# Sparse layer attention: turning three units behind, values for two groups at once, products back batch by batch

## The edit

The weights are turned (transposed) three units behind the scores and multiplied four units behind, with four buffers for weights, maxima and sums in place of three. The values of an even group and the odd one after it are projected together, 128 columns wide, in two steps of the group before the even one; an odd group has six projections. The packed weights are laid out to fit. The products back are made batch by batch, every second step, six steps after the second unit of a batch, from a ring of three buffers of one batch each in place of two buffers of a whole group.

```diff
@@ -136,7 +136,7 @@
         "g_l0f": np.ascontiguousarray(np.concatenate([
             g[f + "wq"].reshape(2, P, 8, 256).transpose(2, 1, 0, 3).reshape(8, P, 512),
             np.tile(g[f + "wk"].reshape(2, P, 8, 1, 64), (1, 1, 1, 2, 1)).transpose(2, 1, 0, 3, 4).reshape(8, P, 256),
-            g[f + "wv"].reshape(2, P, 8, 64).transpose(2, 1, 0, 3).reshape(8, P, 128),
+            np.repeat(g[f + "wv"].reshape(2, P, 4, 128).transpose(2, 1, 0, 3).reshape(4, P, 256), 2, 0),
             g[f + "wo"].reshape(8, 2, P, 256).transpose(0, 2, 1, 3).reshape(8, P, 512)], 2)),
 
         "e_l0f": np.ascontiguousarray(np.concatenate([
@@ -1566,16 +1566,23 @@
 
     def a_of(n):
         g, i = n // 8 + 1, n % 8
-        return [(g, i)] if i < 7 and g < NG else []
+        return [(g, i)] if g < NG and (i < 6 or g % 2 == 0) else []
+
+    def nth(g, i):
+
+        return 7 * g + g % 2 + i + 1
+
+    def all_of(g):
+        return nth(g, 5 if g % 2 else 7)
 
     def o_of(n):
-        g, i = (n - 11) // 8, (n - 11) % 8
-        return [(g, i)] if i < 4 and 0 <= g < NG else []
-
-    STEPS = range(-8, N + 11)
+        u = n - 6
+        return [(u // 8, u % 8 // 2)] if u % 2 and 0 <= u < N else []
+
+    STEPS = range(-8, N + 6)
     uses, place = [], {}
     for n in STEPS:
-        uses += [("A", g, i) for g, i in a_of(n)] + scan.uses(n) + ([("V", n - 3, 0)] if 0 <= n - 3 < N else []) + [("O", g, i) for g, i in o_of(n)]
+        uses += [("A", g, i) for g, i in a_of(n)] + scan.uses(n) + ([("V", n - 4, 0)] if 0 <= n - 4 < N else []) + [("O", g, i) for g, i in o_of(n)]
     for i, u in enumerate(uses):
         place[u] = i
 
@@ -1593,19 +1600,19 @@
             return taken(a + 1)
         if kind == "O":
             return added(4 * a + i + 1)
-        if i == 6:
-            return v_sb(a + 1)
+        if i >= 6:
+            return v_sb(a + i - 5)
         return k_sb(2 * a + i // 3 + 1) if i % 3 == 2 else q_sb(4 * a + i // 3 * 2 + i % 3 + 1)
 
     with ExitStack() as cx:
         sb = k.buffers(cx, "l0f_")
-        slab, out_w = sb("slab", [P, 2, 896]), sb("out_w", [P, 2, 512])
+        slab, out_w = sb("slab", [P, 2, 1024]), sb("out_w", [P, 2, 512])
         wh, wl = sb("slab_h", [P, 2, 768], F32R), sb("slab_l", [P, 2, 768], F32R)
         xh, xl = sb("xTh", [P, 2, TOK], F32R), sb("xTl", [P, 2, TOK], F32R)
-        qT, kT, vt = sb("qT", [P, 2, 2, TOK]), sb("kT", [P, 2, TOK]), sb("v", [P, 2, NT, hd])
-        oT, pr, pT = sb("oT", [P, 2, 2, TOK]), sb("probs", [P, 3, 2, 384]), sb("probsT", [P, 2, 2, 384])
+        qT, kT, vt = sb("qT", [P, 2, 2, TOK]), sb("kT", [P, 2, TOK]), sb("v", [P, 2, NT, 2 * hd])
+        oT, pr, pT = sb("oT", [P, 3, 2, S]), sb("probs", [P, 4, 2, 384]), sb("probsT", [P, 2, 2, 384])
         scan.prepare(cx)
-        neg, tot = sb("neg", [P, 3, 2, 2]), sb("tot", [P, 3, 2, 2])
+        neg, tot = sb("neg", [P, 4, 2, 2]), sb("tot", [P, 4, 2, 2])
 
         def at_pe():
             def project(g, i):
@@ -1625,10 +1632,10 @@
                     for j, (w, x, c) in enumerate(terms):
                         last = pe.matmul(bank, w[:, g % 2, at + c * n + off:at + c * n + off + P], x[:, c, r], start=j == 0, stop=j == 5)
                 else:
-                    w = slab[:, g % 2, 768:896].rearrange("p (c n) -> p c n", c=2)
-                    for t in range(NT):
+                    w, t0 = slab[:, 0, 768:1024].rearrange("p (c n) -> p c n", c=2), 4 * (i - 6)
+                    for t in range(4):
                         for c in range(2):
-                            last = pe.matmul(bank[:, t * hd:(t + 1) * hd], xT[:, c, t * P:(t + 1) * P], w[:, c, :], start=c == 0, stop=c == 1)
+                            last = pe.matmul(bank[:, t * P:(t + 1) * P], xT[:, c, (t0 + t) * P:(t0 + t + 1) * P], w[:, c, :], start=c == 0, stop=c == 1)
                 last.then_inc(*proj.tick())
 
             def score(u):
@@ -1657,7 +1664,7 @@
                     pe.wait_ge(*t_dve(u))
                 for a in range(2):
                     for c in range(3):
-                        last = pe.transpose(ps[:, 4 + a, c * P:(c + 1) * P], pr[:, u % 3, a, c * P:(c + 1) * P], k.ident)
+                        last = pe.transpose(ps[:, 4 + a, c * P:(c + 1) * P], pr[:, u % 4, a, c * P:(c + 1) * P], k.ident)
                 last.then_inc(*turned.tick())
 
             def weigh(u):
@@ -1665,11 +1672,11 @@
                 bank = ring("V", u, 0)
                 pe.wait_ge(*t_act(u + 1))
                 pe.wait_ge(*t_dve(u + 1))
-                pe.wait_ge(*v_sb(g + 1))
+                pe.wait_ge(*v_sb(2 * (g // 2) + 2))
                 pe.wait_ge(*ring_free("V", u, 0))
                 for kt in range(2):
                     for a in range(2):
-                        last = pe.matmul(bank[64 * a:64 * a + 64, kt * P:S], vt[:, g % 2, 2 * b + kt, :], pT[:, u % 2, a, kt * S:kt * S + S - kt * P],
+                        last = pe.matmul(bank[64 * a:64 * a + 64, kt * P:S], vt[:, g // 2 % 2, 2 * b + kt, g % 2 * hd:(g % 2 + 1) * hd], pT[:, u % 2, a, kt * S:kt * S + S - kt * P],
                                          start=kt == 0, stop=kt == 1, tile_position=(0, 64 * a))
                 last.then_inc(*product.tick())
 
@@ -1677,11 +1684,11 @@
                 bank = ring("O", g, i)
                 if i == 0:
                     pe.wait_ge(*out_in[g % 2](g // 2 + 1))
-                    pe.wait_ge(*taken(8 * g + 8))
+                pe.wait_ge(*taken(8 * g + 2 * i + 2))
                 pe.wait_ge(*ring_free("O", g, i))
                 for t in range(2):
                     for c in range(2):
-                        last = pe.matmul(bank[:, t * D:(t + 1) * D], oT[:, g % 2, c, (2 * i + t) * P:(2 * i + t + 1) * P], out_w[:, g % 2, c * D:(c + 1) * D],
+                        last = pe.matmul(bank[:, t * D:(t + 1) * D], oT[:, (4 * g + i) % 3, c, t * P:(t + 1) * P], out_w[:, g % 2, c * D:(c + 1) * D],
                                          start=c == 0, stop=c == 1)
                 last.then_inc(*out_ps.tick())
 
@@ -1692,36 +1699,36 @@
                     project(g, i)
                 for u in scan.uses(n):
                     scan.pe_step(n, ring(*u), ring_free(*u))
-                if 0 <= n - 2 < N:
-                    turn(n - 2)
                 if 0 <= n - 3 < N:
-                    weigh(n - 3)
+                    turn(n - 3)
+                if 0 <= n - 4 < N:
+                    weigh(n - 4)
                 for g, i in o_of(n):
                     project_back(g, i)
 
         def at_act():
             def exponent(u):
                 act.wait_ge(*peaked(u + 1))
-                if u >= 3:
-                    act.wait_ge(*turned(u - 2))
+                if u >= 4:
+                    act.wait_ge(*turned(u - 3))
                 for a in range(2):
                     for qt in range(2):
                         r = slice(0, P) if qt == 0 else slice(P, 384)
-                        last = act.activation(pr[:, u % 3, a, r], ps[:, 2 * (u % 2) + a, r], ACT.Exp, scale=scale,
-                                              bias=neg[:, u % 3, qt, a:a + 1], accum_out=tot[:, u % 3, qt, a:a + 1])
+                        last = act.activation(pr[:, u % 4, a, r], ps[:, 2 * (u % 2) + a, r], ACT.Exp, scale=scale,
+                                              bias=neg[:, u % 4, qt, a:a + 1], accum_out=tot[:, u % 4, qt, a:a + 1])
                 last.then_inc(*weighed.tick())
 
             def take(g, i):
-                act.wait_ge(*proj(7 * g + i + 1))
+                act.wait_ge(*proj(nth(g, i)))
                 bank = ring("A", g, i)
                 if i < 6:
                     if i == 0 and g >= 2:
                         act.wait_ge(*scored(8 * (g - 1)))
                     act.copy(qT[:, g % 2, i % 3, i // 3 * HALF:(i // 3 + 1) * HALF], bank).then_inc(*q_sb.tick())
                 else:
-                    if g >= 2:
-                        act.wait_ge(*product(8 * (g - 1)))
-                    act.copy(vt[:, g % 2].rearrange("p t d -> p (t d)"), bank).then_inc(*v_sb.tick())
+                    if g >= 4:
+                        act.wait_ge(*product(8 * (g - 2)))
+                    act.copy(vt[:, g // 2 % 2, 4 * (i - 6):4 * (i - 5), :].rearrange("p t d -> p (t d)"), bank).then_inc(*v_sb.tick())
 
             def take_turned(u):
                 act.wait_ge(*turned(u + 1))
@@ -1732,14 +1739,14 @@
             def take_out(u):
                 g, b, p = split(u)
                 act.wait_ge(*product(u + 1))
-                if u % 8 == 0 and g >= 2:
-                    act.wait_ge(*out_ps(4 * (g - 1)))
-                act.copy(oT[:, g % 2, p, b * S:(b + 1) * S], ring("V", u, 0)[:, 0:S]).then_inc(*taken.tick())
+                if p == 0 and u >= 6:
+                    act.wait_ge(*out_ps(u // 2 - 2))
+                act.copy(oT[:, u // 2 % 3, p, :], ring("V", u, 0)[:, 0:S]).then_inc(*taken.tick())
 
             def high(g):
                 act.wait_ge(*slab_in[g % 2](g // 2 + 1))
```

(33 more changed lines are left out.)

## The program it belongs to

```python
# xT: the normed input, 4 batches x 256 tokens, 256 channels; hd = 64
for g in range(8):                       # groups
    q = x @ wq[:, 256*g:256*g+256]       # four query heads
    k = x @ wk[:, 64*g:64*g+64]
    v = x @ wv[:, 64*g:64*g+64]
    for b in range(4):
        for head in range(4):
            s = q[b, head] @ k[b].T / sqrt(64) + causal_mask
            o[b, head] = softmax(s) @ v[b]
    h += o.reshape(4, 256, 256) @ wo[256*g:256*g+256]
```

## Baseline

| what | value |
|---|---|
| time, median of 3 runs | 2540.37 us (2539.63 to 2540.49) |
| the profiled execution | 2542.22 us, span 2541.0 us |
| TensorE busy | 2101.2 us, 83% of the span |
| VectorE busy | 1547.9 us, 61% |
| ScalarE busy | 1086.8 us, 43% |
| GpSimd busy | 1076.2 us, 42% |
| the scaling of weights on GpSimd (L1839) | first at 389.1 us, last begins at 736.7 us |

### Its profile

How to read it: one execution, slowest core, us unless ns; L and a number is a source line. 1 busy time by engine, 2 the same in 40 slices (tenths; PEclk the granted TensorE clock), 3 DMA queues, 4 the chain that set the end, 5 groups by cost and what they waited for, 6 DMA issues and landing times. The chain is left out here.

```text
span 2541.0 us, 35784 instructions
## 1 busy us (share of the span) xinstructions
PE 2101.2 (83%) x12933; PEld 1447.7 (57%) x12994; DVE 1547.9 (61%) x2880; ACT 1086.8 (43%) x2193; POOL 1076.2 (42%) x1101
## 2 busy tenths in 40 slices
PE   5666769999984999969757888878999988898777
PEld 2333346666763999954424445545777765555445
DVE  6878755554445777757785555544556545456546
ACT  3245626455442445535172354532444434432443
POOL 2766717545546767756443233331233222232000
PEclk8766689999996999989868898988999999989788
DMA  4222210000004555521001000010000000012000
GB/s 145 68 60 60 60 42 20 12 24 13 10 1 157 182 188 184 176 78 60 33 17 39 3 3 3 3 74 36 1 1 1 1 1 2 17 57 110 2 2 17
DMA packets 49870, 124.55 MB, mean 49 GB/s; under 512 B 5632, under 2 KB 18432, under 8 KB 47520
## 3 DMA queue, kind: packets, MB, share of 16 engines
q1 hardware_dynamic: 48160, 118.07, 14.4%
q0 software_dynamic: 1536, 4.20, 0.5%
HBM read 105.07 MB, written 16.12 MB: 48 GB/s over the span
## 5 line engine op out<-in xcount | busy, mean ns | idle before, releaser
L1839 POOL TENSOR_SCALAR l0f_probs<-l0f_probs,l0f_tot 128x128 f32<-128x128 f32 (+1 forms) x256 | 202.4, 811 | 141.2 <-DVE l0f_tot L1786 140.5
L236 PE MATMUL ps<-kb 128*128 128x512 bf16 x493 | 141.8, 431 | 61.6 <-PEq L239 47.8
L3197 POOL TENSOR_TENSOR l2x_probs<-l2x_probs,l2x_rc 128x512 f32<-128x512 f32 x64 | 66.6, 1041 | 256.6 <-DVE l2x_rc L3098 256.6
L1308 DVE TENSOR_REDUCE l2a_a_max<-ps 128x6 f32<-128x768 f32 x128 | 119.4, 954 | 87.5 <-PE ps L1160 86.9
L1364 POOL TENSOR_SCALAR_AFFINE_SELECT l2a_a_probs<-l2a_a_probs 128x256 f32<-128x256 f32 (+1 forms) x192 | 88.6, 486 | 172.7 <-ACT l2a_a_probs L1270 150.8
L2056 PE MATMUL ps<-l0f_xh,l0f_wh 128*128 128x256 f32 x480 | 146.0, 304 | 0.1
L2173 POOL TENSOR_TENSOR l0f_wl<-l0f_raw,l0f_wh 128x1024 fp32r<-128x1024 f32 x60 | 142.2, 2393 | 0.0
L1710 ACT ACTIVATE l0f_probs<-ps,l0f_neg 128x128 f32<-128x128 f32 (+1 forms) x256 | 104.6, 425 | 87.0 <-DVE l0f_neg L1776 87.0
L2058 PE MATMUL ps<-l0f_xh,l0f_wl 128*128 128x256 f32 x480 | 136.1, 284 | 0.0
L2057 PE MATMUL ps<-l0f_xl,l0f_wh 128*128 128x256 f32 x480 | 136.1, 284 | 0.0
L3038 ACT ACTIVATE l2x_probs<-ps,l2x_neg,l2x_rs 128x256 f32<-128x256 f32 x128 | 71.1, 559 | 146.8 <-DVE l2x_neg L3088 146.7
(11 more groups left out here) (722 smaller groups left out, 5819.1 us busy)
## 6 DMA issues: line engine op xcount, KB each, us to landing
l0f_raw<-in_e_l0f SPq DMA_DIRECT2D x60, 512.0 KB, 4.0
l0x_bc<-scratch_bc SPq DMA_DIRECT2D x32, 512.0 KB, 4.7
l0f_raw_d<-in_e_l0f SPq DMA_DIRECT2D x60, 256.0 KB, 3.3
scratch_rows<-zero SPq DMA_DIRECT2D x1, 3840.0 KB, 19.0
l0f_xb<-scratch_rows SPq DMA_DIRECT2D x15, 256.0 KB, 3.1
scratch_results<-l0f_yb SPq DMA_DIRECT2D x15, 256.0 KB, 2.3
l0f_slab<-in_g_l0f SPq DMA_DIRECT2D x8, 448.0 KB, 3.5
l2f_ew<-in_e_l2f SPq DMA_DIRECT2D x8, 384.0 KB, 3.0
```

The lines of the kernel that those rows point to most:

```text
L236: self.pe.matmul(bank, self.identb, self.kb[:, 0:512], start=True, stop=True)
L1308: dve.tensor_reduce(M[:, 2 * half:2 * half + 2, j, :], src.rearrange("p a (c n) -> p a c n", c=NB_), AX.X, ALU.max).then_inc(*unit_max.tick())
L1839: last = pool.tensor_scalar(pr[:, u % 3, a, r], pr[:, u % 3, a, r], tot[:, u % 3, qt, a:a + 1], None, ALU.mult)
```

## Measured

The edit saved 0.93% of the run time.

The changed kernel takes 2515.47 us, the median of four runs (2513.59 to 2527.62), against 2540.43 us for the kernel before in the same comparison. The ratio is 0.9907, with a 95% interval of 0.9886 to 0.9927: about 24 us off, with room from 18 to 29.

The account below looks back on a forecast made before the run. The prediction took TensorE's in-order queue to bound the kernel where the change acts. Its terms, 14 + 8 + 5 = 27 us, took 2540.4 to about 2513 us, 8 times in 10 between 2503 and 2525.

Parts of the forecast that it names:

- The bound: From about 390 to 750 us, TensorE's in-order queue bounds the kernel; its pauses are transposes waiting for weights scaled by GpSimd.
- The values, 14 us: TensorE's value projection: 128-column records at 120 to 130 ns, two groups in 3.8 to 4.2 us, removing 13 to 15 us.
- The longer lag, 8 us: Transposes' waits for scaled weights: turning three units behind removes 11 us, less about 3 for new waits in short steps.
- The products back, 5 us: End of the stage: three of the last group's four products back run while the chain drains, worth 5 us.
- The other side: Shared two-bank ring: TensorE waits 1 us at each of 32 products back, ending about 2545 us; slower overall given 0.03.
- The sum: Whole kernel: 14 + 8 + 5 = 27 us off, from 2540.4 to about 2513 us.
- The first two terms: In the stage: 14 us from projecting two groups' values together and 8 us from turning three units behind.
- The third: At the stage's end: 5 us from running three of the last four products back during the drain.

## Review

### Why the prediction was right

The forecast was 2513 us, between 2503 and 2525, and the time is 2515.47. The main cause of the gain is this: TensorE's queue bounds the stage (the attention that the change touches, 382.5 us before); half the records of the value projection are gone, 14.2 us of its time; and turning the softmax weights (TensorE's transposes of them) three units behind the scores lets it use that time in place of waiting for GpSimd, which scales them. With these two parts alone the kernel took 0.9903 of the time before and its stage 359.3 us; with the products back batch by batch as well, the changed kernel takes 0.9907 (2515.47 us) and 360.8 us. With the turning alone put back to two units behind, the changed kernel takes 2536.26 us and its stage 384.2 us, as long as before.

**The bound.** The prediction said that TensorE's queue sets the pace and that its pauses are waits of the transposes for scaled weights. That held: TensorE was busy for 356.4 of the stage's 382.5 us before, and 13.1 us of its 26.1 idle ones were waits for GpSimd. The others lay at the stage's two ends, at the products back and in one wait of 3.3 us marked "issue".

**The values, 14 us.** The forecast put a record of 128 columns at 120 to 130 ns and the shed time at 13 to 15 us. A record took 118 ns of the queue against 113 for one of 64 columns (3.62 us from the first of 32 to the next matmul), and the group's busy sum fell from 30.2 to 16.0 us. A record of 256 columns takes 241 ns (1.93 us for eight), so at that rate one of 128 would take 120 ns and one of 64 only 60: the narrow records paid for a floor near 113 ns. The weight load, of the same 128 columns for both, may be that floor; no run separates it. The Trainium skill, "TensorE: Matmul & The Clock Gate", section "LDWEIGHTS (loading the stationary operand)", has a load's time follow its columns, at columns / 1.2 ns. By that 128 columns are 107 ns (an estimate from the page). The spacing of 113 ns is 6% above it, while the record of a single load lasts 186 to 192 ns in the same trace.

What the forecast missed is that this time is not free to have: with the values for two groups as the only change the stage fell by 9.4 us, since the waits for GpSimd rose from 13.1 to 18.0.

**The longer lag, 8 us.** The mechanism was right and the size was off. Alone it took 11.8 us off the stage: 12.4 us of waits for GpSimd went and 2.6 us of others came, against the 11 and 3 that the forecast counted, and TensorE's busy time fell by 2.7 us, which no run explains. In company it is worth more by the stage: 13.8 us beside the values (373.1 to 359.3) and 23.4 us beside the values and the products back (384.2 to 360.8), because without the longer lag the products back had cost 11.0 us (373.1 to 384.2). Setting the fills aside (the stretch up to the first scaling of weights, which ran at 0.82 or 0.89 of the full clock), these three are 15.4, 21.8 and 9.5 us. The whole times do not show this growth: the lag alone took 0.80% off, and in full company 0.53% (0.9960 to 0.9907), which the intervals do not tell apart.

The forecast took the chain from score to scaled weights as a sum of durations, with GpSimd as its slowest link at 3 us. The runs showed another link: a unit's reciprocal stands in VectorE's queue behind the next unit's maximum, and in steps with a key copy behind a projection of TensorE as well. In the changed kernel with the turning two units behind, GpSimd stood idle 5.23 us for a reciprocal of 0.17 us. With only the reciprocal moved to the head of the step, the kernel before went to 2531.27 us (ratio 0.9951, stage 373.2 us), and the changed kernel turning two units behind went from 2536.26 to 2524.70 us (ratios 0.9960 and 0.9925). Its stage gave back 15.7 of the 23.4 us, 2.8 of them in the drain behind the last scaling, at a higher granted clock (1.00 in place of 0.78), which no run ties to the order; its waits for GpSimd fell from 22.1 to 13.7 us. The rest came only with the longer lag. The longer lag with the reciprocal first was not run.

That VectorE does not pass by the waiting instruction is what the timelines show: it stood idle 1.97 us for the key copy's projection while the reciprocal, whose exponent was done, stood behind.
The new waits were foreseen and were larger than foreseen. The forecast allowed 3 us for short steps that wait for a copy behind the exponent. The transposes have 11.6 us of such idle time now, against 3.3 before, so 8.3 us are new. The spread of the products back makes part of them: without it they are 7.3 us in all, 4.0 of them new.

**The products back, 5 us.** These are the products with the output weights, and this term was wrong. The prediction let three of the last group's four run while the chain drains. Two did: 3.72 us are left behind everything in place of 7.14. But there was hardly any idle time left to run in. The forecast saw TensorE pause while the chain drains, but the longer lag takes most of that pause away by itself: behind the last scores TensorE waited 2.88 us for scaled weights before, and 0.73 us with the values and the lag alone. The spread also makes short steps beside long ones: five transposes of the last group now wait 0.81 us each, where two did without it. So against the kernel with values and lag alone the drain, behind the last scaling, fell by 2.5 us, and the middle of the stage grew by 5.5. As the only change the products back left the time where it was (a ratio of 0.9986 with an interval that holds 1), and the stage read 5.3 us longer: every second step is short, and in the last group the transposes behind it wait 1.79 us for GpSimd. With the changed kernel's products back put back to four in a row, the stage read 1.5 us shorter, and the times are the same within their noise: 0.9903 of before, and 0.9907 with them batch by batch.

**The other side.** The prediction's way to 2545 us was a two-bank ring that blocks at each product back. It did not come about: the waits of the products back for a bank were 4.2 us after and 4.6 us before, all for the pieces of the scan.

**The sum.** 27 us were forecast and 24 measured by the ratio, and that they lie so close is in part luck. The first two terms, forecast at 22 us, gave 23.2 in the stage by themselves. The third gave no gain in place of 5, and the stage of the changed kernel is 21.7 us shorter: 16.6 us of busy time, 14.2 of it the values, and 5.1 of idle time. The rest of the difference between the two profiled executions, 6.9 us, lies outside the stage, in code that the change leaves as it was and that differs by as much between other kernels here. The largest piece with a cause in sight is the router, 2.2 us shorter: the granted clock there was 0.60 before and 0.72 after, and its gate's 32 matmuls took 5.65 and 4.05 us. What the end of the stage does to that clock was not tried.

### What to carry to other kernels

When one queue bounds a stage, taking work out of its steps also takes the time in which the other engines' chain ran: here a third of the 14.7 us that the values for two groups shed came back as waits. One part of a change may take away the idle time that another is to fill, so ask of each what is left once the others are in. Measure each part of such a change alone and left out, and read the stretch that it touches, since here code that nobody edited moved the whole time by as much as an edit did. Before buying another buffer for a longer lag, look in the timeline at the link that the idle engine waits for: a short instruction that stands behind an unrelated wait in an in-order queue can be moved without a buffer, and here that alone took 9.3 us off the stage. Work moved ahead of a drain gains only if the engine is idle where it lands.

### What the runs showed of the hardware

A float32 matmul of 128 moving columns took hardly more of TensorE's queue than one of 64: 118 and 113 ns a record at full granted clock, each with its own weight load, while one of 256 columns took 241 ns. The fill of the stage took 21.3 us at a granted clock of 0.88 or 0.89 and 22.8 or 22.9 us at 0.82, with the same matmuls. In it TensorE starts after a pause of more than 9 us, and its first projections follow each other at 0.43 us, the later ones at 0.23 us: 6 at the slower pace in the changed kernel, 14 in the one with values and lag alone. So this stretch moved by 1.5 to 1.6 us with its clock between the profiled executions; what sets which of the two it draws was not tried.
